# A graph network's edge stage: GpSimd's row gathers written out, with indices read in place

### What is the reference?

```python
edge_emb = edge_attr @ W_edge + b_edge              # 20000 x 128 by 128 x 512
msg = jax.nn.relu(node_feats[src] + edge_emb)       # a row of node_feats for each edge
aggr = jax.ops.segment_sum(msg, dst, num_segments=N)
h = (1.0 + eps) * node_feats + aggr                 # then two MLPs with layer norms
```

### Which lines change?

The loop on GpSimd (first 32 tiles, three turns of 32, last 32) becomes 160 gathers in a row with constant addresses. Before, the indices of four tiles were copied from `src_index` into a ring `gather_index`, and GpSimd waited for the copy; now each gather takes its column of `src_index` itself. The increments of the semaphore `fence`, which nobody waits for, go too. A path for badly ordered edges (`general > PADDED`) keeps its copy, of one column; it doesn't run with these inputs.

```diff
-        gather_index = keep("gather_index", [P, 16], I32)
+        gather_index = keep("gather_index", [P, 1], I32)
...
-            def gathers(j):
-                for r in range(2 * EPW):
-                    t = 2 * EPW * j + r
-                    need(g, edge_z_ready, t - 7)
-                    at_ = r % 16
-                    if r % 4 == 0:
-                        g.sem_inc(fence, 1)
-                        g.tensor_copy(gather_index[:, at_:at_ + 4], src_index[:, bass.ds(t, 4)]).then_inc(gather_index_ready, 1)
-                        need(g, gather_index_ready, 8 * j + r // 4 + 1)
-                    g.sem_inc(fence, 1)
-                    g.indirect_dma_start(gathered(r), None, x3_table[:, :],
-                                         bass.IndirectOffsetOnAxis(ap=gather_index[:, at_:at_ + 1], axis=0)).then_inc(
-                                             rows_gathered[r % 8], 16)
-                    if r % 4 == 0 and not (isinstance(j, int) and j == 0 and r < 4):
-                        attr_lo(4 * j + r // 8, (r // 4) % 2)
-            window_loop(g, gathers)
+            for t in range(ET):
+                need(g, edge_z_ready, t - 7)
+                g.indirect_dma_start(gathered(t), None, x3_table[:, :],
+                                     bass.IndirectOffsetOnAxis(ap=src_index[:, t:t + 1], axis=0)).then_inc(rows_gathered[t % 8], 16)
+                if t % 4 == 0 and t > 0:
+                    attr_lo(t // 8, (t // 4) % 2)
```

More of the change, by code:

```diff
@@ L763, in _ @@
                         g.sem_inc(fence, 1)
-                        g.tensor_copy(gather_index[:, 0:1], src_index[:, bass.ds(t, 1)]).then_inc(gather_index_ready, 1)
-                        g.wait_ge(gather_index_ready, GEN_G + d * ET + t + 1)
+                        g.tensor_copy(gather_index[:], src_index[:, bass.ds(t, 1)]).then_inc(gather_index_ready, 1)
+                        g.wait_ge(gather_index_ready, d * ET + t + 1)
                         g.sem_inc(fence, 1)
                         g.indirect_dma_start(gathered_rows[:, 0], None, x3_table[:, :],
-                                             bass.IndirectOffsetOnAxis(ap=gather_index[:, 0:1], axis=0)).then_inc(rows_gathered[0], 16)
+                                             bass.IndirectOffsetOnAxis(ap=gather_index[:], axis=0)).then_inc(rows_gathered[0], 16)
                 g.wait_ge(edge_window_copied, GEN_W + NT)
```

### What did one profiled run look like?

The page is one execution under the profiler, slowest core; times in us unless marked ns, Lnnn a source line. Parts: engine busy times, 40 slices in busy tenths (PEclk is TensorE's granted clock), DMA queues, the critical chain, the costliest instruction groups (busy, mean ns, idle before and its releaser), DMA issues.

```text
span 1595.8 us, 20268 instructions
## 1 busy us (share of the span) xinstructions
PE 1476.8 (93%) x6718; PEld 1153.8 (72%) x6718; DVE 927.9 (58%) x1561; ACT 499.6 (31%) x852; POOL 398.6 (25%) x570
## 2 busy tenths in 40 slices
PE   6989999999999999999999899498989878999995
PEld 4668887887887887878878688355555547878884
DVE  7666514343243333333355566589999975897554
ACT  7760312122122132222232211044544442332210
POOL 1001000100101010013001122477777752442111
PEclk9999799999999999999999999799999998999997
DMA  2010212122122121152531101377777753100111
GB/s 108 1 67 40 79 55 91 39 98 112 53 99 102 49 104 54 39 219 107 202 119 53 34 33 40 117 223 226 221 231 220 219 151 112 40 27 27 40 40 47
DMA packets 52367, 157.17 MB, mean 98 GB/s; under 512 B 7888, under 2 KB 8400, under 8 KB 49488
## 3 DMA queue, kind: packets, MB, share of 16 engines
q1 hardware_dynamic: 33104, 93.41, 17.0%
q0 software_dynamic: 19200, 62.93, 12.0%
HBM read 124.86 MB, written 31.46 MB: 98 GB/s over the span
## 4 chain that ended last, share of the span: by engine, by line
PE 67%; DVE 11%; issue 9%; POOL 8%; DMA 2%; ACT 2%; POOLq 0%; DVEq 0%; ACTq 0%; SPq 0%
PE banks L1849 13%; PE banks L1851 13%; PE banks L1850 13%; PE banks L1914 11%; POOL gathered L751 3%; PE banks L1801 3%; PE banks L1837 3%; POOL gathered_more L751 3%; PE banks L1947 3%; DMA gathered_more<-x_table,gather_index 2%; PE banks L1712 1%; PE banks L1818 1%; PE banks L1867 1%; DVE banks L1545 1%; PE banks L2041 1%
## 5 line engine op out<-in xcount | busy, mean ns | idle before, releaser
L1849 PE MATMUL banks<-w_first,x_agg_split 128*128 128x512 f32 x400 | 160.5, 401 | 4.5 <-DVE x_agg_split L1474 2.5
L1851 PE MATMUL banks<-w_first,x_agg_split 128*128 128x512 f32 x400 | 156.8, 392 | 0.0
L1850 PE MATMUL banks<-w_first,x_agg_split 128*128 128x512 f32 x400 | 156.6, 391 | 0.0
L698 POOL DMA_DIRECT2D g_spill<-g_out x40 | 21.9, 546 | 494.4 <-DVE r_out L1356 457.2
L1849 PE MATMUL banks<-w_hi,split 128*128 128x512 f32 x320 | 132.5, 414 | 11.0 <-DVE split L1586 5.9
L1849 PE MATMUL banks<-w_second,h_transposed 128*128 128x512 f32 x320 | 125.6, 393 | 7.0 <-DVE h_transposed L1345 7.0
L1851 PE MATMUL banks<-w_hi,split 128*128 128x512 f32 x320 | 127.9, 400 | 0.0
L1850 PE MATMUL banks<-w_lo,split 128*128 128x512 f32 x320 | 127.6, 399 | 0.0
L1851 PE MATMUL banks<-w_second,h_transposed 128*128 128x512 f32 x320 | 125.4, 392 | 0.0
L1850 PE MATMUL banks<-w_second,h_transposed 128*128 128x512 f32 x320 | 125.0, 391 | 0.0
L1351 DVE TENSOR_TENSOR h_nodes<-banks,bias_first 128x512 f32<-128x512 f32 x40 | 27.6, 691 | 143.5 <-PE banks L1851 135.2
(11 more groups left out here) (241 smaller groups left out, 3324.8 us busy)
## 6 DMA issues: line engine op xcount, KB each, us to landing
w_stage<-in_w_dram SPq DMA_DIRECT2D x8, 2048.0 KB, 8.0
g_spill<-g_out POOLq DMA_DIRECT2D x40, 256.0 KB, 2.3
r_spill<-r_out POOLq DMA_DIRECT2D x40, 256.0 KB, 2.6
g_raw<-g_spill SPq DMA_DIRECT2D x8, 1280.0 KB, 8.2
r_ring<-r_spill SPq DMA_DIRECT2D x40, 256.0 KB, 2.7
edge_attr_raw<-in_edge_attr_dram SPq DMA_DIRECT2D x40, 256.0 KB, 2.6
w_raw<-in_w_dram SPq DMA_DIRECT2D x32, 256.0 KB, 4.0
x_for_residual<-x_spill SPq DMA_DIRECT2D x20, 256.0 KB, 2.6
```

Of the source, the lines that this page charges most:

```text
L1849: nc.tensor.matmul(out, xh[:, c], wh[:, k, :], start=start and k == 0, stop=False)
L1850: nc.tensor.matmul(out, xh[:, c], wl[:, k, :], start=False, stop=False)
L1851: last = nc.tensor.matmul(out, xl[:, c], wh[:, k, :], start=False, stop=stop and k == KT - 1)
```

### What were the times without the change?

| | |
|---|---|
| time, median of 3 runs | 1594.35 us (1593.55 to 1594.88) |
| profiled execution, its own time | 1597.49 us |
| its span | 1595.8 us |
| PE (TensorE) busy | 1476.8 us (93%) |
| DVE (VectorE) busy | 927.9 us (58%) |
| ACT (ScalarE) busy | 499.6 us (31%) |
| POOL (GpSimd) busy | 398.6 us (25%) |
| software DMA queue | 19200 packets, 62.93 MB |

### Faster or slower?

The edit saved 0.97% of the run time.

| | before | after |
|---|---|---|
| time, median of 4 runs | 1594.14 us | 1580.17 us (1578.86 to 1581.92) |
| ratio to before | | 0.9903, 95% interval 0.9884 to 0.9923 |
| span of the profiled execution | 1595.8 us | 1580.2 us |
| POOL instructions in the trace | 570 | 530 |

The kernel is 14 us faster (the quotient of the two medians is 0.9912, inside the interval), and all of it comes from the edge stage. From the start of VectorE's first addition of gathered rows to that of its last the traces have 276.8 us before (1032.2 to 1309.0, so the stage lies somewhat earlier than the 1040 to 1325 us given ahead) and 262.4 us after (1031.2 to 1293.6). The first gather starts 1.07 us earlier, at 1027.71 us instead of 1028.78 us, because no copy of indices stands before it. Together that is 15.5 us of the 15.6 us between the spans.

The account below looks back on a forecast made before the run. GpSimd was taken to pace the edge stage, VectorE to limit it afterwards: of at most some 18 us of VectorE idle time, 13 us were counted, including about 1 us for the first copy, giving 1581 us, range 1574 to 1589 us.

Parts of the forecast that it names:

- GpSimd sets the pace before the change: Edge stage: the chain of waits runs almost wholly through GpSimd's gathers and their gaps, 6.88 us for four tiles.
- 0.99 us less on GpSimd in each group of four tiles: Edge stage: the 0.20 us index copy and 0.79 us wait go, leaving GpSimd about 5.9 us a group.
- VectorE becomes the limit: Edge stage: VectorE, busy for 35.25, 37.85 and 37.96 of 40 us by stretch, limits the kernel after the change.
- Only VectorE's idle time can be won, at most some 18 us, and 13 us with the start: Edge stage: VectorE's idle time bounds the gain at some 18 us; 13 us counted, including about 1 us for first copy.
- the 12 us counted: Edge stage: VectorE's idle time won, within the 13 us counted that include about 1 us for the first copy.
- at most 6.6, 9 and 3 us: Edge stage: VectorE idle time to win in the first eight, middle 24 and last eight groups; the last about 3 us.
- the hold-ups: Edge stage: GpSimd's subtractions might hold up VectorE for longer, part of the case of 0.3 us more per group.
- The way to the other side: Edge stage: GpSimd stops for ScalarE's high half or holds up VectorE longer; 0.3 us more per group, about 1606 us; slower: 0.04.

### Why was the prediction right?

The main cause: in the edge stage GpSimd's issuing of gathers set the pace, and for every four tiles it made a copy of indices and waited 0.79 us for it. With that copy and wait left in and only the loop written out, the kernel took 1594.5 us, a ratio of 0.999 (0.9975 to 1.0004) to the kernel before beside it; without them it took 1580.2 us, a ratio of 0.9903 (0.9884 to 0.9923). The prediction was 1581 us.

- **GpSimd sets the pace before the change: right.** With VectorE's one-hot matrices left out for 128 of the 160 tiles the old kernel kept its time, a ratio of 1.0005 (0.9981 to 1.0029).
- **0.99 us less on GpSimd in each group of four tiles: too large.** The usual gap of 0.30 us between two gathers came back in the place of the copy and its wait, so 0.69 us went, and GpSimd alone needs 6.2 us a group instead of 6.9 us, not 5.9 us. This did not reach the sum, because GpSimd's new pace isn't the limit: a group takes 6.61 us, and GpSimd now waits 12.8 us in the stage for ScalarE.
- **VectorE becomes the limit: right, but not as a fixed amount of work.** With the one-hots left out for 128 tiles the new kernel's ratio to before fell to 0.9832 (0.9778 to 0.9886), and a group took 6.31 us instead of 6.61 us. But 24 more subtractions of 0.60 us on VectorE cost nothing that the times show, a ratio of 0.9901 (0.987 to 0.9932): the one-hots took 10.2 us less, since GpSimd's subtraction, which holds them up, met them less.
- **Only VectorE's idle time can be won, at most some 18 us, and 13 us with the start: the right size, in part by luck.** The idle time fell by 8.6 us, from 17.1 to 8.5 us, and not by the 12 us counted. The one-hots gave another 9.1 us, 5.3 us of it where they met GpSimd's subtraction, and the additions took 3.0 us back. That makes the 14.4 us of the stage, to within the rounding, and 1.07 us came from the earlier first gather, as counted. By stretch the prediction had at most 6.6, 9 and 3 us; the stretches became 3.2, 8.0 and 3.2 us shorter. The profile before showed one-hots of 1.40 us beside those of 0.27 us; the prediction named the hold-ups as a risk only, and counted all busy time as work that stays.
- **The way to the other side: it came in part.** GpSimd does stop in its subtraction for ScalarE's high half, nine times, but then the gathers are far enough ahead: after its first addition VectorE waited for rows for 0.7 us in the whole stage instead of 14.0 us. The hold-ups became shorter, not longer.

With the copies kept but made four tiles ahead, so that nothing waited for them, the time was 1588.7 us, a ratio of 0.995 (0.993 to 0.997). The waits are therefore about half of the gain. The other half belongs to the copies, with the ring and the semaphore steps that go with them, and goes through the moment at which GpSimd's subtraction meets a one-hot: 39 of them lost 41.6 us there with copies and 33.5 us without. The traces show what shifts that moment: 17 of the copies made ahead began during VectorE's splits of weights and took 0.61 to 0.70 us instead of 0.20 us, and 5.9 us of the 7.3 us of difference lie where those splits are. No run without the splits tests this.

### What carries over to other kernels?

If a busy engine has instructions of one form with very different durations, look at what the neighbour does in the long ones: their extra time can be a wait inside the busy time, as it was here, and can shrink or grow with a change that doesn't touch that engine. When something is taken off a paced engine, subtract what comes in its place (here a gap of 0.30 us) and ask which engine is next. A small copy with a wait behind it on the engine that sets the pace costs its round trip each time; read the operand in place; making the copy earlier won only about half as much here (a ratio of 0.995 against 0.9903).

### What was not expected of the hardware?

An indirect DMA that takes its indices from a column of a 128x160 tile costs GpSimd about the same as one from a narrow ring: 942 ns at the least in both kernels, a median of 947 ns after and of 956 and 965 ns (by buffer) before, a mean of 971 and 966 ns, and a median of 3.8 us to landing in both. A copy of 128x4 indices on GpSimd took 0.20 us on average where the engine then waited for it, but 0.39 us when it was made ahead (15.3 us for 40): 17 of these began during a split of weights on VectorE and lasted until 0.04 us after its end, and 22 of the other 23 took about 0.20 us.
